# The skip term of a state-space layer: from TensorE's accumulation to two GpSimd operations

**Trace summary.** The page is one execution under the profiler, slowest core; times in us unless marked ns, Lnnn a source line. Parts: engine busy times, 40 slices in busy tenths (PEclk is TensorE's granted clock), DMA queues, the critical chain, the costliest instruction groups (busy, mean ns, idle before and its releaser), DMA issues. The chain is left out here.

```text
span 3199.5 us, 97159 instructions
## 1 busy us (share of the span) xinstructions
PE 2532.5 (79%) x36864; PEld 2108.9 (66%) x36864; DVE 2063.7 (65%) x5136; ACT 1232.4 (39%) x3189; POOL 1168.9 (37%) x1283
## 2 busy tenths in 40 slices
PE   6779993677777777777777999139977999997999
PEld 6667772566666666666666777127756788885776
DVE  4676662777676676663567666358754777775776
ACT  3365551333333343331437555111114565563110
POOL 2214543545344444330222444565003545442000
PEclk9889996798988888887888999559985999997999
DMA  5114442000000000000311444322000000000000
GB/s 155 44 36 141 140 140 67 27 24 24 24 17 24 24 17 24 17 4 4 103 44 40 141 141 139 106 79 66 1 29 1 1 1 0 0 0 27 14 21 20
DMA packets 120871, 154.09 MB, mean 48 GB/s; under 512 B 20362, under 2 KB 102682, under 8 KB 120450
## 3 DMA queue, kind: packets, MB, share of 16 engines
q0 software_dynamic: 26016, 71.08, 7.9%
q1 hardware_dynamic: 94434, 77.07, 7.6%
HBM read 98.01 MB, written 50.07 MB: 46 GB/s over the span
## 5 line engine op out<-in xcount | busy, mean ns | idle before, releaser
L570 POOL DMA_INDIRECT s_ffn_xg<-xn_rows,s_ffn_row_index x286 | 270.7, 946 | 461.2 <-PE s_ffn_xT_ps L761 249.8
L2282 DVE STREAM_TRANSPOSE s_attn_S<-s_attn_o 128x128 f32<-128x128 f32 x256 | 79.3, 310 | 261.1 <-PE s_attn_o L2463 253.0
L2463 PE MATMUL s_attn_o<-s_attn_MQ,s_attn_S 32*32 32x40 f32 x8192 | 152.5, 211 | 99.5 <-issue 63.9
L409 PE MATMUL s_ffn_y_ps<-s_ffn_w_hi,s_ffn_xT_hi 128*128 128x512 f32 x512 | 216.4, 423 | 1.8 <-DVE s_ffn_odd L941 1.5
L195 PE MATMUL s_ffn_xT_ps<-ident,s_ffn_en_xn 128*128 128x128 f32 x256 | 59.1, 318 | 186.6 <-DVE s_ffn_en_xn L164 184.2
L409 PE MATMUL s_ffn_y_ps<-s_ffn_w_lo,s_ffn_xT_hi 128*128 128x512 f32 x512 | 204.0, 398 | 0.0
L409 PE MATMUL s_ffn_y_ps<-s_ffn_w_hi,s_ffn_xT_lo 128*128 128x512 f32 x512 | 203.9, 398 | 0.0
L2463 PEld LDWEIGHTS s_attn_o<-s_attn_MQ,s_attn_S 32*32 32x32 f32 x8192 | 127.4, 118 | 110.5 <-issue 108.3
L687 DVE TENSOR_TENSOR s_ffn_exT_lo<-s_ffn_xT_ps,s_ffn_exT_hi 128x256 fp32r<-128x256 f32 x286 | 121.4, 424 | 121.4 <-ACT s_ffn_exT_hi L607 120.4
L936 DVE SCALAR_TENSOR_TENSOR x<-s_ffn_y_ps,s_ffn_combine,x 128x256 f32<-128x256 f32 x256 | 123.4, 482 | 109.7 <-PE s_ffn_y_ps L409 62.6
L409 PE MATMUL s_ffn_gu_ps<-s_ffn_gu_hi,s_ffn_exT_hi 128*128 x572 | 186.4, 326 | 0.4 <-issue 0.3
(11 more groups left out here) (392 smaller groups left out, 8276.4 us busy)
## 6 DMA issues: line engine op xcount, KB each, us to landing
ys_rows<-s_ffn_ys SPq DMA_DIRECT2D x286, 128.0 KB, 1.7
xn_rows<-s_ffn_en_xn SPq DMA_DIRECT2D x64, 128.0 KB, 1.7
s_ffn_xg<-xn_rows,s_ffn_row_index POOLq DMA_INDIRECT x286, 2.8
x<-in_L_attn_x_dram SPq DMA_DIRECT2D x4, 1024.0 KB, 9.8
s_ffn_staged<-n_L_ffn_expert_gate_dram SPq DMA_DIRECT2D x16, 256.0 KB, 4.0
s_ffn_staged<-in_L_ffn_expert_up_dram SPq DMA_DIRECT2D x16, 256.0 KB, 4.3
s_ffn_staged<-n_L_ffn_expert_down_dram SPq DMA_DIRECT2D x8, 512.0 KB, 5.9
s_ffn_staged<-in_L_ffn_expert_w_dram SPq DMA_DIRECT2D x16, 256.0 KB, 5.1
```

Of the source, the lines that this page charges most:

```text
L409: mm = nc.tensor.matmul(out, l, r, start=(start and n == 0), stop=(stop and n == 2))
L570: nc.gpsimd.indirect_dma_start(xg[:, i % XG, :], None, xn_rows, bass.IndirectOffsetOnAxis(ap=row_index[:, i:i + 1], axis=0)).then_inc(xg_l ...
L2463: mm = nc.tensor.matmul(o_ps[u % 2][h, at:at + STEP], S[h, bg, :], MQ[h, u // 2 % 2, u % 2, bg, half * STEP:(half + 1) * STEP], start=Fals ...
```

**Old kernel.**

| | before |
|---|---|
| median time | 3207.05 us (3204.73 to 3208.86) |
| time of the profiled execution | 3201.3 us |
| its span in the profile | 3199.5 us |
| granted TensorE clock, mean of the span | 0.886 |
| busy over the span: TensorE matmul, VectorE, ScalarE, GpSimd | 79%, 65%, 39%, 37% |

**Computes.**

```python
xBC = silu(conv(inputs @ W_in.T)); x, Bc, Cc = split(xBC)      # x: 8 heads of 64 channels
xd  = x4 * dtp[..., None]
y   = Y_diag(Cc, Bc, L, xd) + Y_off(Cc, cs, prev_state)        # within a chunk + from the state before
y   = y + D[None, None, :, None] * x4                          # the skip term, one D per head
t   = y * silu(z)
out = (t * rsqrt(mean(t * t) + EPS) * norm_w) @ W_out.T
```

**Patch.**

`skip_diag` and its four set-up operations, and the four fp32 matmuls per unit that put the skip term into `yd_ps`, are taken out; `within` now starts the bank afresh. GpSimd gets two operations per unit: `dx = x_tok * D`, and, once VectorE has written the state's share into `y`, `y = y + dx`. VectorE's sum with `yd_ps` waits for that second one, and ScalarE's copy into `x_tok` also waits until `dx` of two units before has been made.

```diff
-            for c in range(XB):
-                nc.gpsimd.tensor_tensor(heads(skip_diag[:, c, :]), heads(g.ident[:]), d_skip[:, 2 * c:2 * c + 2]
-                                        .unsqueeze(2).broadcast_to([P, 2, HD]), ALU.mult)
...
                 nc.gpsimd.tensor_tensor(heads(xdd[:, b, :]), heads(xd[:, b, :]), per_head(to_end, t),
                                         ALU.mult).then_inc(xdd_done, 1)
-                pool.wait_ge(before_put, n + 1)
+                at_least(pool, skip_done, n - 1)
+                nc.gpsimd.tensor_tensor(heads(dx[:, b, :]), heads(x_tok[:, b, :]),
+                                        d_skip[:].unsqueeze(2).broadcast_to([P, H, HD]), ALU.mult).then_inc(dx_done, 1)
+                pool.wait_ge(dx_done, n + 1)
+                pool.wait_ge(off_done, n + 1)
+                nc.gpsimd.tensor_tensor(y[:, b, :], y[:, b, :], dx[:, b, :], ALU.add).then_inc(skip_done, 1)
                 at_least(pool, state_done, n - 1)
...
                 at_least(act, xd_done, n - 1)
+                at_least(act, dx_done, n - 1)
                 nc.scalar.copy(x_tok[:, b, :], tok_ps[:]).then_inc(tok_got, 1)
...
                 dve.wait_ge(within_put, n + 1)
-                dve.wait_ge(off_done, n + 1)
+                dve.wait_ge(skip_done, n + 1)
                 nc.vector.tensor_tensor(y[:, b, :], yd_ps[:], y[:, b, :], ALU.add).then_inc(y_done, 1)
...
-            def skip_and_before(j, b):
-
+            def before(j, b):
                 n = j * B + b
-                at_least(pe, y_done, n)
-                for c in range(XB):
-                    nc.tensor.matmul(yd_ps[:, c * P:(c + 1) * P], xs[:, c, b, :], skip_diag[:, c, :], start=(c == 0),
-                                     stop=False, skip_group_check=True)
                 at_least(pe, state_done, n)
...
                 pe.wait_ge(xd_done, n + 1)
+                at_least(pe, y_done, n)
                 for h in range(H):
                     cols = slice(h * HD, (h + 1) * HD)
-                    mm = nc.tensor.matmul(yd_ps[:, cols], score[:, b, h, :], xd[:, b, cols], start=False,
-                                          stop=(h == H - 1), skip_group_check=True)
+                    mm = nc.tensor.matmul(yd_ps[:, cols], score[:, b, h, :], xd[:, b, cols], start=True, stop=True)
```

More of the change, by code:

```diff
@@ L1041, in ssd @@
         dt_bias, a_log, d_skip = (st.sb(n, [P, H]) for n in ("dt_bias", "a_log", "d_skip"))
-        skip_diag = st.sb("skip_diag", [P, XB, P])
         tri = st.sb("tri", [P, P])
@@ L1063, in ssd @@
         zs = st.sb("zs", [P, 2, B, DI])
-        x_tok, xd, xdd, y, u = (st.sb(n, [P, B, DI]) for n in ("x_tok", "xd", "xdd", "y", "u"))
+        x_tok, xd, xdd, dx, y, u = (st.sb(n, [P, B, DI]) for n in ("x_tok", "xd", "xdd", "dx", "y", "u"))
         gb = st.sb("gb", [P, B, 2 * P])
@@ L1086, in ssd @@
         xd_done, xdd_done, decayed = sem("xd_done"), sem("xdd_done"), sem("decayed")
-        score_done = sem("score_done")
+        score_done, dx_done, skip_done = sem("score_done"), sem("dx_done"), sem("skip_done")
         decay_put, decay_got = [sem(f"decay_put{q}") for q in range(2)], [sem(f"decay_got{q}") for q in range(2)]
@@ L1154, in _ @@
             pool.wait_ge(loaded, 16 * N_LOADED)
-            g.wait_constants(pool)
-            for c in range(XB):
-                nc.gpsimd.tensor_tensor(heads(skip_diag[:, c, :]), heads(g.ident[:]), d_skip[:, 2 * c:2 * c + 2]
-                                        .unsqueeze(2).broadcast_to([P, 2, HD]), ALU.mult)
             pool.wait_ge(w_hi, 1)
@@ L1633, in body @@
                     transpose_x(j + 1)
-                skip_and_before(j, 0)
+                before(j, 0)
                 pe.wait_ge(csT_got, j + 1)
@@ L1646, in body @@
                 chunk_in(j, 1)
-                skip_and_before(j, 1)
+                before(j, 1)
                 decays(j, 1)
```

**Effect.** The edit hardly moved the run time (-0.4%).

The changed kernel takes 3198.50 us (15 runs, 3189.40 to 3204.77) against 3208.86 us for the kernel before in the same comparison: ratio 0.996, 95% interval 0.9946 to 0.9973. In a second comparison it took 3200.79 against 3215.35 us, ratio 0.9963 (0.9953 to 0.9974). So it is faster by 0.3 to 0.5%, about 12 us, where 24 us were forecast.

The account below looks back on a forecast made before the run. TensorE was taken to bound the steady state-space stage. From 3207 us, 28.8 us of skip passes came off and 5 us for late steps went back on, giving 3183 us, 8 times in 10 between 3174 and 3201.

Parts of the forecast that it names:

- TensorE bounds the stage, and the skip passes cost it 0.90 us per unit: State-space stage: TensorE busy 99.82 of 100 us; the eight skip passes hold 0.90 us per unit, 28.8 us over 32 units.
- Every us taken from TensorE shortens the stage unless another engine is late: Steady state-space stage: TensorE has no visible wait, so removing 28.8 us of its work gives a bound of 3178 us.
- GpSimd has room, and its two operations stay off the path: GpSimd, idle half the time, runs two new operations, about 2.1 us per unit, 67 us in all, before VectorE's sum.
- Contention costs VectorE about 1.0 us in the second unit, and the slack of 2.04 us just suffices: Second unit: convolution beside GpSimd 0.81 against 0.42 us each; slack loses 0.9 us to shorter TensorE work, 1.0 to contention.
- The 5 us taken off for late steps: State-space stage: some 5 us added to the forecast time for steps where the slack of 2.04 us doesn't suffice.
- A slower kernel if VectorE stands still for all of GpSimd's new work: Each step: matmuls wait 3.1 us where 1.8 is saved, 21 us more in all, 3228 us; slower at 0.09.

**Why the prediction was only half right.**

**Main cause.** TensorE's work did get shorter by the forecast amount, but a step of the stage's loop (both sequences, two units) as short as that isn't held: TensorE waits for VectorE's scores (which its last matmuls of a unit read), since GpSimd's new operations read SBUF beside VectorE's and slow them, and its granted clock falls to half (1.2 of 2.4 GHz) more often. In the 14 steady steps of the changed kernel's first trace, 25.2 us should have gone and 13.6 did (398.0 to 384.5). Six of these steps run at full clock and take 26.86 us in the mean instead of 27.88 - 1.8 = 26.08, mostly because the scores come late (in two of the six, 0.3 us of it is a wait for VectorE's normalised input): 6 x 0.78 = 4.7 us. In the other eight the clock falls, and they take 27.91 us in the mean, 8 x 1.83 = 14.6 us over 26.08, where five such steps of the kernel before cost 5 x 1.53 = 7.7 us; so 6.9 us more. A part of that is late scores and input again: with the skip term left out altogether a step with one fall takes 27.33 us.

The clock alone is enough to keep the gain there. With the skip term left out and nothing new on GpSimd, the scores are in time again, but the clock falls in 13 of the 14 steps instead of 5, and they take 383.2 us against the changed kernel's 384.5 and 381.8. So 10.4 us of the 25.2 are lost to the clock alone (398.0 - 383.2 = 14.8 gained), and taking the contention away brings nothing back in the steady steps. That late scores alone would keep as much, 14 x 0.78 = 10.9 us, is an estimate; no run held the clock. That the measured 3198.50 us lies within the stated 3174 to 3201 comes from the width of the range: the clock stands in none of the forecast's terms.

**TensorE bounds the stage, and the skip passes cost it 0.90 us per unit: right.** With the passes gone and memsets in place of the new operations, a step at full clock took 26.09 us against 27.88, 1.79 us for two units.

**Every us taken from TensorE shortens the stage unless another engine is late: wrong.** That is the step that failed: the forecast put the change in TensorE's granted clock at nothing. With no skip term at all and no engine late, the whole kernel gained 18.4 us (3207.79 to 3189.38, interval of the ratio 0.9926 to 0.9959), not the 28.8 of 32 units at 0.90; with half of the passes left in, it gained as much or more, 22 us (3215.35 to 3193.14, 0.9906 to 0.9954). The rows that the forecast rested on had the sign in them, a mean clock of 0.98 in a stage where TensorE never waited. The traces show where the clock falls and what it costs; they do not settle why it falls in nearly every step at this length and in every third at another.

**GpSimd has room, and its two operations stay off the path: right for the waits, not for what they move.** VectorE's sum never waited for GpSimd's in the changed kernel. But the two take 1.13 and 1.33 us in the mean, not 1.04, and they push GpSimd's state product onto the scores of the first unit.

**Contention costs VectorE about 1.0 us in the second unit, and the slack of 2.04 us just suffices: mis-sized.** The six convolution operations grew by 2.26 us (3.70 to 5.96). The forecast priced the overlap by the mean of three operations, 0.81 us, as if all three ran beside GpSimd's products. The trace before shows that the third did not: the first two took 0.94 and 1.26 us, the third 0.47 like those behind it. In the changed kernel four operations meet a product or a sum of GpSimd and take 1.26 to 1.52 us, and the last two, clear of them, 0.47. With two memsets in place of GpSimd's new operations, which write SBUF but read nothing, the convolution operations beside them took 0.47 us as well. And the first unit was not looked at: its scores went from 1.29 to 2.64 us, with a slack of 1.20 us. The 5 us taken off for late steps would have had to be 11, by that estimate, had the clock stayed full in all 14 steady steps; it did so in six.

**A slower kernel if VectorE stands still for all of GpSimd's new work: did not come.** Its premise was nearly met in the second unit, where VectorE's convolution grew by 2.26 us beside two new operations of 1.22 and 1.36 us. But it put the work of both units, 4.2 us, ahead of one unit's scores, and a step at full clock came 0.78 us late where 1.8 us were saved. With two such operations (the sum into a scratch tile) beside the full TensorE work, the kernel before took 3207.92 against 3207.79 us.

Left open: at full clock a step takes 26.3 to 26.4 us when GpSimd's sum goes to a scratch tile, and 26.7 to 26.9 with the real sum. GpSimd's real sum lasts 1.34 us against 1.10 (medians); whether its operands or the later state product make the difference was not tried apart. Nor does the stage explain that the kernel with the scratch sum took 3190 us and the changed one 3198 to 3201: the intervals of their ratios overlap, and in the two profiled executions (3187.8 and 3196.9 us) the difference lies ahead of the stage, which begins at 2454.3 and 2464.4 us. What the stage has beside its 14 steady steps differs by 6 us between the two traces of the changed kernel, so these traces can't tell whether the contention costs anything there.

**What to carry to other kernels.**

Work moved to GpSimd is not free when it reads SBUF beside VectorE operations with two SBUF operands: count what VectorE does during exactly those us, unit by unit, against the slack of each unit. When TensorE is never idle and its mean clock is a little under 1, cut the trace at the loop's steps and look at the clock of each: a shorter step may be paid back by more drops, and here taking out half of the work was worth as much as all of it. Run the change without its replacement first; that shows what the removal alone can bring.

**What the runs showed of the hardware.**

TensorE's clock fell while its row stood at full busy (the ends of matmuls are modelled, so a full row is not an array at its peak). Windows of 1 us of the kernel without skip term and new operations, ahead of and in a drop:

```profile
2602.00:2603.00 1.00, 1.00 (x3) 0.18 (x2) 0.05 (x1) 1.00 (x4) 0.84 (x2) 1.00 0.00 0
2603.00:2604.00 1.00, 1.00 (x5) 0.57 (x5) 0.96 (x2) 0.15 (x1) 0.33 (x1) 1.00 0.00 0
2604.00:2605.00 1.00, 1.00 (x6) 0.52 (x5) 1.00 (x2) 0.60 (x1) 0.93 (x1) 1.00 0.00 0
2605.00:2606.00 1.00, 1.00 (x9) 0.93 (x9) 1.00 (x2) 0.39 (x1) 1.00 (x2) 1.00 0.00 0
2606.00:2607.00 1.00, 1.00 (x7) 1.00 (x6) 1.00 (x3) 0.79 (x2) 0.83 (x3) 0.53 0.00 0
2607.00:2608.00 1.00, 1.00 (x7) 1.00 (x6) 1.00 (x3) 0.00 (x0) 1.00 (x3) 0.50 0.00 0
```

Ahead of it TensorE runs the state product and the decay tables (from 2602.76, the latter partly with 40-row operands), few instructions with sparse weight loads (0.18 to 0.57 us busy per us), and the drop itself falls on the dense projections behind them. A step with one drop took 1.23 us more than one without it with the memsets (27.33 against 26.10), 1.39 us with half of the passes and 1.53 us in the kernel before.

In the kernel without skip term, the drops of steps 4 to 15 begin 17.3 to 17.6 us into their step and 27.31 us apart, and a step with one drop lasts 27.33 us: each drop meets the next step at nearly the same place. That the drops keep coming for this reason is argued from the trace and was not tried.
